# Softmax masks added on TensorE, the exponential read from PSUM with the negated maximum as bias

## The edit

Both attentions get their masks from tables of 128 x 128 that GpSimd makes once. TensorE adds a table to the score squares before the scores, in the same PSUM accumulation: by the identity, as two matmuls of 512 columns a group in layer 0 (fp32r) and two of 256 columns (high and low part) in layer 3. Entries for the other graph of the tile are -4e9, masked ones -1e9. VectorE takes the negated maximum of the whole squares from PSUM; ScalarE takes the exponential from PSUM, one instruction a square, with that maximum as bias, into the squares; VectorE sums and scales whole squares. The memsets of the squares and of the blank scores go.

```diff
+            for g in range(2):
+                r, other = (slice(NODES * h, NODES * (h + 1)) for h in (g, 1 - g))
+                link(pool.memset(far[r, r], 0.0))
+                link(pool.memset(far[r, other], -OTHER_GRAPH))
+            link(pool.tensor_scalar(masked, adj_bd, 0.0, -NEG, ALU.is_le, ALU.mult))
+            link(pool.tensor_tensor(mask0[:], far, masked, ALU.add))
...
+            link(pool.tensor_scalar(bias3[:, 0, :], masked, 1.0, None, ALU.mult))
+            link(pool.tensor_tensor(bias3[:, 1, :], masked, raw(bias3[:, 0, :]), ALU.subtract))
...
 # layer 0, GpSimd
-            for s in S:
-                pool.memset(attn_bd[s], 0.0).then_inc(bd_zero, 1)
...
-                if slot == 5:
-                    pool.memset(sc[s], -NEG).then_inc(blank_ready[s], 1)
 # layer 0, ScalarE, slot 7
-                    act.activation(sc[s], sc[s], ACT.Exp).then_inc(exp_ready[s], 1)
+                    for j in range(2 * NJ):
+                        ins = act.activation(attn_bd[s][:, j, :], squares(s)[:, j, :], ACT.Exp,
+                                             bias=sm_max[:, s, j:j + 1])
+                    ins.then_inc(exp_ready[s], 1)
 # layer 0, VectorE, slots 6 and 8
-                    for r in rows_b:
-                        c.step(dve.copy_predicated(sc[s][r], pos_bits[r].unsqueeze(1).to_broadcast(
-                            [NODES, 2 * NJ, NODES]), squares(s)[r, :, r]))
-                    c.settle()
-                    c.step(dve.tensor_reduce(sm_max[:, s, :], sc[s], AX_X, ALU.max))
-                    c.settle()
-                    c.step(dve.tensor_tensor(sc[s], sc[s], sm_max[:, s, :].unsqueeze(2).to_broadcast(full),
-                                             ALU.subtract))
+                    dve.tensor_reduce(sm_max[:, s, :], squares(s), AX_X, ALU.max, negate=True).then_inc(sc_ready[s], 1)
...
-                    c.step(dve.tensor_reduce(sm_sum[:, s, :], sc[s], AX_X, ALU.add))
+                    c.step(dve.tensor_reduce(sm_sum[:, s, :], attn_bd[s], AX_X, ALU.add))
...
-                    for r in rows_b:
-                        dve.tensor_tensor(attn_bd[s][r, :, r], sc[s][r],
-                                          sm_inv[r, s, :].unsqueeze(2).to_broadcast([NODES, 2 * NJ, NODES]),
-                                          ALU.mult).then_inc(at_ready[s], 1)
+                    dve.tensor_tensor(attn_bd[s], attn_bd[s], sm_inv[:, s, :].unsqueeze(2).to_broadcast([P, 2 * NJ, P]),
+                                      ALU.mult).then_inc(at_ready[s], 1)
 # layer 0, TensorE, slot 6
+                    for g in range(2):
+                        pe.matmul(squares(s)[:, g * NJ:(g + 1) * NJ, :], ident_r[:],
+                                  mask0[:].unsqueeze(1).to_broadcast([P, NJ, P]),
+                                  start=True, stop=False, skip_group_check=True)
...
-                                               qkT[s][f, 1, h2, q], start=True, stop=True)
+                                               qkT[s][f, 1, h2, q], start=False,
+                                               stop=n == TILES - 1 and h2 == HEADS // 2 - 1, skip_group_check=True)
 # layer 3, ScalarE, slots 4 and 7
                         ins = act.activation(qk3[s][:, m, :], feature_major(s, 0)[:, m, :], ACT.Identity,
-                                             bias=qk3_bias[:, m:m + 1])
+                                             bias=qk3_bias[:, m:m + 1], scale=1.0 if m else float(ATT3) ** -0.5)
...
-                    act.activation(at3[s], at3[s], ACT.Exp).then_inc(exp3_ready[s], 1)
+                    for n in range(TILES):
+                        ins = act.activation(bd3[s][:, n, :], token_major(s, 0, P)[:, n, :], ACT.Exp,
+                                             bias=sm_max[:, s, n:n + 1])
+                    ins.then_inc(exp3_ready[s], 1)
 # layer 3, VectorE, slot 6: L1653 to L1669 give way to
+                    dve.tensor_reduce(sm_max[:, s, 0:TILES], token_major(s, 0, P), AX_X, ALU.max, negate=True)\
+                       .then_inc(sc3_ready[s], 1)
 # layer 3, TensorE, slot 6
+                    for part in range(2):
+                        pe.matmul(token_major(s, 0, P), ident_r[:],
+                                  bias3[:, part, :].unsqueeze(1).to_broadcast([P, TILES, P]),
+                                  start=part == 0, stop=False, skip_group_check=True)
```

More of the change, by code:

```diff
@@ L40 @@
 NEG = 1e9
+OTHER_GRAPH = 4e9
 SQUARINGS = 24
@@ L157, in build_program @@
     ahatT = sb("ahatT", [P, P])
[L158 to L161, removed]
+    mask0 = ctx.enter_context(nc.sbuf_tensor("mask0", [P, P], F32R))
+    bias3 = ctx.enter_context(nc.sbuf_tensor("bias3", [P, 2, P], F32R))
+    ident_r = ctx.enter_context(nc.sbuf_tensor("ident_r", [P, P], F32R))
     parent_gamma = sb("parent_gamma", [P, 1])
@@ L398, in build_program @@
     big = sq(P)
+    masked, far = sq(P), sq(P)
     def ps0(b):
@@ L478, in _ @@
             pool.wait_ge(small_loaded, 10 * 16)
[L479 to L483, removed]
+            for g in range(2):
[4 more added lines that the diff above has]
+            link(pool.tensor_tensor(mask0[:], far, masked, ALU.add))
+            link(pool.tensor_scalar(masked, adj_bd, 0.0, -NEG, ALU.is_equal, ALU.mult))
+            link(pool.tensor_tensor(far, far, masked, ALU.add))
+            link(pool.tensor_scalar(masked, adj_bd, scal[:, 0:1], None, ALU.mult))
+            link(pool.tensor_tensor(masked, masked, far, ALU.add))
+            link(pool.tensor_scalar(bias3[:, 0, :], masked, 1.0, None, ALU.mult))
+            link(pool.tensor_tensor(bias3[:, 1, :], masked, raw(bias3[:, 0, :]), ALU.subtract))
+            link(pool.tensor_scalar(ident_r[:], ident[:], 1.0, None, ALU.mult))
+            link(pool.tensor_scalar(qk3_bias[:, 0:1], qk3_bias[:, 0:1], float(ATT3) ** -0.5, None, ALU.mult))
             link(pool.tensor_scalar(parent_gamma[:], col[:, 0:1], 0.0, scal[:, 1:2], ALU.is_gt, ALU.mult))
@@ L597, in build_program @@
     end_phase()
-    xr0, sc_words, hbuf, x1, vt, x1b, x2b = ([buf(G2) for _ in S] for _ in range(7))
+    xr0, zt_words, hbuf, x1, vt, x1b, x2b = ([buf(G2) for _ in S] for _ in range(7))
     attn_bd = [buf(HEADS * TILES, P) for _ in S]
@@ L605, in build_program @@
     y_t = x2b_t
-    sc = [v.rearrange("p (j m) -> p j m", m=NODES) for v in sc_words]
-    zT_f = [blocks_of(v) for v in sc_words]
-    pos_bits = pos_mask[:].bitcast(mybir.dt.int32)
+    zT_f = [blocks_of(v) for v in zt_words]
     fm = [w0r(2, KD, GROUP) for _ in S]
@@ L616, in up_ps @@
             "p (m n) -> p m n", m=HID0 // P)
-    (xr0_loaded, mixed, mixed_ready, product_done, turned, blank_ready, fm_hi, fm_ready,
+    (xr0_loaded, mixed, mixed_ready, product_done, turned, fm_hi, fm_ready,
      var_ready, rstd_ready, x_ready, biased_ready, qkv_done, qkv_ready, sc_done, sc_ready, exp_ready, at_ready,
      atT_ready, up_done, gelu_ready, var2_ready, rstd2_ready, y_made, yx_ready, y_ready, y_stored) = (sems(n) for n in
-                  ("xr0_loaded", "mixed", "mixed_ready", "product_done", "turned", "blank_ready",
+                  ("xr0_loaded", "mixed", "mixed_ready", "product_done", "turned",
                    "fm_hi", "fm_ready", "var_ready", "rstd_ready", "x_ready", "biased_ready",
@@ L626, in build_program @@
                    "y_stored"))
-    bd_zero = psem("bd_zero")
-    rows_b = [slice(NODES * b, NODES * (b + 1)) for b in range(2)]
     FM = 2
@@ L634, in build_program @@
         dve={1: 26, 2: 31, 3: 35, 6: 51, 8: 60, 11: 77, 12: 80, 13: 85, 15: 100, 16: 104, 17: 111},
-        pool={1: 29, 3: 45, 5: 47, 11: 78, 13: 80, 15: 104, 16: 108, 17: 119},
+        pool={1: 29, 3: 45, 11: 78, 13: 80, 15: 104, 16: 108, 17: 119},
         sp={2: 56, 4: 68, 18: 122})
@@ L737, in _ @@
         def _(dve):
-            steps = Steps(dve, "l0_dve", {1: 1 + LN_STATS, 2: LN_AFFINE, 6: 4, 8: 2, 11: 1 + LN_STATS,
+            steps = Steps(dve, "l0_dve", {1: 1 + LN_STATS, 2: LN_AFFINE, 8: 2, 11: 1 + LN_STATS,
                                           12: LN_AFFINE - 1})
@@ L741, in _ @@
             ahead(dve, var2_ready, by=2)
-            dve.wait_ge(bd_zero, STREAMS)
             def split_lo(s, count, half):
@@ L766, in stage @@
                 if slot == 6:
-                    dve.wait_ge(blank_ready[s], turn + 1)
                     dve.wait_ge(sc_done[s], turn + 1)
-                    alone(dve, waits_passed)
-                    full = [P, 2 * NJ, NODES]
-                    for r in rows_b:
-                        c.step(dve.copy_predicated(sc[s][r], pos_bits[r].unsqueeze(1).to_broadcast(
-                            [NODES, 2 * NJ, NODES]), squares(s)[r, :, r]))
-                    c.settle()
-                    c.step(dve.tensor_reduce(sm_max[:, s, :], sc[s], AX_X, ALU.max))
-                    c.settle()
-                    c.step(dve.tensor_tensor(sc[s], sc[s], sm_max[:, s, :].unsqueeze(2).to_broadcast(full),
-                                             ALU.subtract))
```

(28 more changed lines are left out.)

## The computation

```python
# layer 0, 4 heads of 64
scores = jnp.einsum('bhnd,bhmd->bhnm', q, k) / np.sqrt(hd)
scores = jnp.where(adjacency[None, None] > 0, scores, -1000000000.0)
attn = jax.nn.softmax(scores, axis=-1)
o = jnp.einsum('bhnm,bhmd->bhnd', attn, v)
...
# layer 3, one head of 128
scores = jnp.einsum('bnh,bmh->bnm', Q, K) * scale
scores = scores + parent_child_mask[None] * alpha
scores = jnp.where(neighbor_mask[None] == 0, -1000000000.0, scores)
attn = jax.nn.softmax(scores, axis=-1)
```

## The kernel as it stood

| quantity | value |
|---|---|
| median of 3 runs | 2433.43 us |
| the profiled execution | 2434.57 us, its span 2432.8 us |
| TensorE matmuls busy | 2220.7 us (91%) |
| VectorE busy | 1561.0 us (64%) |
| ScalarE busy | 1181.5 us (49%) |
| GpSimd busy | 496.7 us (20%) |
| mean granted TensorE clock | 0.979 |

### One profiled run, no edit

How to read it: one execution, slowest core, us unless ns; L and a number is a source line. 1 busy time by engine, 2 the same in 40 slices (tenths; PEclk the granted TensorE clock), 3 DMA queues, 4 the chain that set the end, 5 groups by cost and what they waited for, 6 DMA issues and landing times. The chain is left out here.

```text
span 2432.8 us, 37529 instructions
## 1 busy us (share of the span) xinstructions
PE 2220.7 (91%) x13647; PEld 1966.1 (81%) x13647; DVE 1561.0 (64%) x3053; ACT 1181.5 (49%) x2039; POOL 496.7 (20%) x937
## 2 busy tenths in 40 slices
PE   5989989999987989999999999999997997968886
PEld 4888878888877988888888889888886997956665
DVE  4898898889884554443334433444443887868887
ACT  1443443344333347644445434434433667857775
POOL 3344334434430000000000000000000220045555
PEclk9999999999998999999999999999998998989999
DMA  3110111011003210000000000000001330012211
GB/s 93 31 53 18 34 52 34 26 43 52 14 31 104 60 46 18 18 18 1 1 1 18 18 1 1 1 1 1 1 1 48 110 115 5 0 48 61 61 62 46
DMA packets 76394, 81.73 MB, mean 34 GB/s; under 512 B 6544, under 2 KB 74000, under 8 KB 75408
## 3 DMA queue, kind: packets, MB, share of 16 engines
q1 hardware_dynamic: 76304, 80.51, 10.7%
HBM read 55.33 MB, written 25.17 MB: 33 GB/s over the span
## 5 line engine op out<-in xcount | busy, mean ns | idle before, releaser
L298 PE MATMUL ps<-R 128*128 128x256 f32 (+3 forms) x8520 | 1493.0, 335 | 40.6 <-DVE R L747 17.3
L298 PEld LDWEIGHTS ps<-R 128*128 128x128 f32 x8520 | 1327.9, 190 | 189.8 <-DVE R L747 22.0
L1179 ACT ACTIVATE late_half<-ps,lstm_bias 128x512 f32<-128x512 f32 (+2 forms) x460 | 283.0, 669 | 383.3 <-PE ps L298 383.2
L340 POOL TENSOR_TENSOR ln_veps<-ln_mv,eps_tile 128x2 f32<-128x2 f32 x128 | 29.1, 227 | 1286.5 <-DVE ln_mv L323 1286.5
L822 PE MATMUL ps<-H 128*128 128x256 f32 x1024 | 237.8, 381 | 3.0 <-ACT H L729 1.7
L822 PEld LDWEIGHTS ps<-H 128*128 128x128 f32 x1024 | 188.9, 191 | 26.3 <-ACT H L703 2.0
L1214 DVE TENSOR_TENSOR late_half<-late_half 128x1024 f32<-128x1024 f32 (+2 forms) x32 | 37.6, 1176 | 186.8 <-ACT late_half L1179 186.8
L1176 ACT ACTIVATE late_half<-late_half 128x1024 f32<-128x1024 f32 (+2 forms) x66 | 68.1, 1032 | 124.4 <-DVE late_half L1219 78.5
L1216 DVE TENSOR_TENSOR late_half<-late_half 128x1024 f32<-128x1024 f32 (+2 forms) x32 | 37.6, 1176 | 132.6 <-ACT late_half L1179 132.6
L366 DVE SCALAR_TENSOR_TENSOR H<-H,ln_rstd 128x256 f32<-128x256 f32 x192 | 108.4, 606 | 6.9 <-POOL ln_rstd L333 3.2
L1223 DVE TENSOR_TENSOR H<-late_half 128x1024 f32<-128x1024 f32 (+2 forms) x34 | 45.9, 1349 | 89.2 <-ACT late_half L1179 89.2
(11 more groups left out here) (207 smaller groups left out, 3071.6 us busy)
## 6 DMA issues: line engine op xcount, KB each, us to landing
H<-in_x SPq DMA_DIRECT2D x64, 256.0 KB, 4.0
residual<-H SPq DMA_DIRECT2D x32, 256.0 KB, 2.2
H<-residual SPq DMA_DIRECT2D x32, 256.0 KB, 3.0
arena<-residual SPq DMA_DIRECT2D x32, 256.0 KB, 2.7
residual<-arena SPq DMA_DIRECT2D x32, 256.0 KB, 2.2
H_state<-residual SPq DMA_DIRECT2D x32, 256.0 KB, 2.8
out<-H_state SPq DMA_DIRECT2D x32, 256.0 KB, 2.2
arena<-in_wih SPq DMA_DIRECT2D x4, 1024.0 KB, 4.9
```

The lines of the kernel that those rows point to most:

```text
L298: mm = pe.matmul(out, lhsT(a), rhs(b), start=start and n == 0, stop=stop and n == len(PASSES) - 1)
L1179: ins = act.activation(into[q][:, m, 0:x.cols], gate_ps(q, m, x.cols), ACT.Tanh if q == TANH_G else ACT.Sigmoid, bias=lstm_bias[:, x.p - 1 ...
```

## Measured

Run time went down by 2.3%.

| | before | after |
|---|---|---|
| median of 4 runs | 2433.18 us (2431.39 to 2433.72) | 2376.36 us (2375.52 to 2377.93) |
| profiled execution / span | 2434.57 / 2432.8 us | 2375.64 / 2373.8 us |
| mean granted TensorE clock | 0.979 | 0.983 |

The ratio is 0.9769, 95% interval 0.9757 to 0.9781: the kernel is 57 us, 2.3%, faster.

What follows compares the result with a forecast made beforehand. TensorE was taken to bound layer 3 after the change and layer 0, where VectorE's waits also cost. 2433.4 us less 22 (layer 3) and 12 (layer 0) made 2399 us, range 2378 to 2421 us.

Steps and rivals of the forecast that it cites:

- layer 3 waiting for VectorE before and bounded by TensorE afterwards: Layer 3: TensorE idles 1.4 us a group, nearly all for VectorE; VectorE drops from 7.6 to about 5.3, so TensorE bounds.
- layer 3's subtraction took 1.3 us beside a GpSimd instruction: Layer 3, slot 6: the change removes 2.7 us of VectorE work a group, 1.3 of them this subtraction.
- the size of layer 3's new pace: Layer 3: a group goes from about 8.5 to 7.8 us, giving back 22 us over 32 groups.
- Layer 0 was forecast at 12 us: Layer 0: from 20.4 us a group, a net saving of 0.4 us, 12 us over 32 groups.
- Its idle time: Layer 0: TensorE idles 1.5 us a group, released by VectorE; 0.9 of it was expected to go.
- The freed VectorE time in layer 0: Layer 0: seven instructions of about 0.7 us give way to three at about 1.2, saving 1.3 us a group.
- The eight exponentials of layer 0: Layer 0: ScalarE's exponential grows from 0.6 to about 2.2 us a group, with ScalarE only 40% busy.
- The tables' making on GpSimd: Before layer 0: the tables cost GpSimd some 6 us, inside its 10.7 us wait.
- The way to a slower kernel: Layer 0: exponentials delay PSUM evictions by 1.6 us a group, 2478 us; a third, nothing won, 2444; slower by over 0.2%: 0.05.

## Looking back

### Why the prediction missed

The main cause of the measured 57 us is that one VectorE instruction a group, the subtraction of the maximum, left the engine that paced both layers. It is the part of the change that folds the maximum into the exponential's bias. With only that part made in layer 3 the kernel took 2388.2 us instead of 2430.9 (42.7 us less); with only that part made in layer 0 it took 2410.0 instead of 2431.2 (21.2 less). These two sum to 63.9 us, more than the whole change gave. The rest of the change, the masks' move to TensorE with whole squares on VectorE and ScalarE, gave nothing on top. With layer 3 changed as a whole and layer 0 left, the kernel took 2392.3 us, 4 us more than with layer 3's subtraction alone. In the traces layer 1 began at 747.3 us before, at 724.9 us with layer 0's subtraction alone gone and at 733.1 with the whole change. The two subtraction parts were not run together, and the masks' move was not run with the subtraction kept, so what it would have given by itself is not shown.

Point by point:

- The prediction had layer 3 waiting for VectorE before and bounded by TensorE afterwards. That was right. TensorE's share of busy time rose from 84% to 97%, and its 32 us of waits for VectorE, in 220 us, fell to 2 in 200 us.
- The prediction saw that layer 3's subtraction took 1.3 us beside a GpSimd instruction, and priced its removal with that. It did not see that this one standstill was the greater part of what there was to gain. With GpSimd's addition left out and VectorE's instructions all kept, the subtraction fell from a median of 1318 ns to 291, and the kernel took 30.0 us less, three quarters of the 38.6 that the whole change of layer 3 gave. The Trainium skill, page "SBUF — State Buffer", section "SBUF: two separate sides", says that a VectorE instruction with two SBUF inputs and a GpSimd one that reads SBUF exclude each other for a whole instruction. The traces agree: the subtraction has two SBUF inputs, took 0.92 to 1.32 us in the 30 groups where it ran beside GpSimd's addition and 0.29 us in the two where it did not, while VectorE's additions with one operand in PSUM ran beside the same GpSimd instruction in their usual 0.69 and 0.68 us.
- The step that failed is the size of layer 3's new pace. It was forecast at 7.8 us a group: 7.1 of TensorE's busy time, 0.26 for the mask matmuls, 0.4 of idle that stays. Measured: 7.20 us, so 22 us became 38 in the steady part, and 40.7 with the layer's ends. All three terms were too large, and the measured ones, 6.81, 0.15 and 0.23, sum to 7.19. Idle was 0.23 us (3% of 7.20). The mask matmuls cost 0.15: with them left out a group took 7.05. And 7.1 us was no floor. In the kernel before TensorE was busy 201.69 of 240 us at 8.43 us a group, which is 7.08 us. With layer 3's subtraction alone moved it was busy 202.64 of 210 us at 7.06 us a group, which is 6.81 us for the very same matmuls: busy time had waits' edges in it.
- In the timeline after the change one sees what these edges are:

```profile
2305.91 0.61 PE L1707 MATMUL ps<-H_state 128*128 128x128 f32 x4
...
2306.36 0.61 PE L1719 MATMUL ps<-H_state 128*128 128x128 f32 x4
...
2306.80 0.60 PE L1676 MATMUL ps<-ident,H_state 128*128 128x128 f32 x4
...
2307.24 0.60 PE L1683 MATMUL ps<-ident,H_state 128*128 128x128 f32 x4
```

  Four matmuls are shown 0.60 us long, but the next four start 0.44 us after their start. With work right behind, the last 0.16 us are covered. Before each wait they stand alone and count as busy. The kernel before waited 74 times in 240 us of layer 3, 2.6 times a group, and the one with the subtraction alone moved 26 times in 210 us, 0.9 a group. That is 1.7 edges of 0.16 us less, 0.28 us, where 0.27 us of busy time went. The Trainium skill, page "TensorE: Matmul & The Clock Gate", section "Step-by-step: what each phase is for", says that the drain of a matmul overlaps the fill of the next, and that an isolated one can't hide it; the trace agrees, with the 0.16 us above, as far as the profile's modelled ends of matmuls can show it.
- The two traces' spans differ by 59 us where the forecast had 34. Of the 25 us between, 19 are layer 3, 2 are layer 0, and 4 are scatter in the middle layers. The time fell only 1.6 us below the range, so that it left the range at all is partly chance; the 19 us of layer 3 are not.
- Layer 0 was forecast at 12 us and gave 14.2, but by errors that cancelled. A group took 20.07 us before, not 20.4, and 19.63 after. TensorE was busy 443.39 of 480 us before and 458.45 after. Its idle time was to fall by 0.9 us a group and fell by 0.65 (from 1.53 to 0.88). Its busy time was to grow by the 0.5 us of the two mask matmuls and grew by 0.21 (from 18.54 to 18.75). That nets 0.44 us where 0.4 was forecast, and is luck. Left out, the mask matmuls gave back 4.0 us in the trace, 0.14 a group, and nothing that the times can tell.
- The freed VectorE time in layer 0, 1.3 us forecast and 1.1 measured (422.42 of 480 us busy before, 403.96 after, so 17.66 and 16.52 us a group), was near for a mixed reason. The three new instructions take 3.9 us, not 3.6, because the scaling takes 1.46 in the mean; but the layer norm's scaling on the same engine (six a group) fell from 605 to 558 ns in the mean, which was not in the sum.
- The eight exponentials of layer 0 were sized right (2.2 us forecast; 2.16 to 2.18 measured), but a wait of VectorE for them was not in the sum: it is 0.43 us a group. The whole change's layer 0 ends 8 us behind the one with the subtraction alone gone. The mask matmuls account for 4 of these. Whether that wait or the order of the slots makes the other 4 is not shown.
- The tables' making on GpSimd, about 4 us more in the first 40 us, was hidden, as forecast, where some 6 us were expected: the first matmul of layer 0 starts at 41.4 us, against 41.7 before.
- The way to a slower kernel was that longer exponentials hold up by 1.6 us a group the evictions for which TensorE waits. It did not come about: no kernel with eight exponentials in layer 0 was slower.

### What to carry to other kernels

Before pricing a change, look for the one instruction on the pacing engine that is several times as long as its neighbours of one shape, and read what ends with it: here a standstill of 1.0 us a group, next to a GpSimd instruction, was worth 30 us, and moving the masks on top of it nothing. A subtraction ahead of an exponential can ride as its bias on ScalarE. Here that took nothing on TensorE or VectorE, and on ScalarE two exponentials of 345 ns for one of 310 in layer 3, and 2.0 us for 0.63 in layer 0; both kernels were faster. Try that part alone before moving more. And do not take TensorE's busy time in a stretch with waits for its floor: here that was 0.27 us of 7.08 too much.

### What the runs showed that was not expected

- VectorE was busy 88% both before and after layer 0's subtraction was taken away (211.47 and 210.93 of 240 us), and yet the layer shortened by just that instruction's time, 0.70 us a group for 0.69. TensorE was the busier engine there, at 92%, but in 480 us it waited 35 us for VectorE, and VectorE 23 us for TensorE. So a share of 88% did not mean that VectorE had room.
- In the kernel after, the scaling of the whole squares in layer 0 has two SBUF inputs as well. In 24 of the 32 groups it runs beside no 128x512 instruction of GpSimd and takes 1.22 or 1.23 us. In the other 8, one in each turn, it runs beside one of about 1.3 us and takes 2.02 to 2.29 us:

```profile
239.56 1.27 POOL L688 TENSOR_TENSOR H<-H 128x512 f32<-128x512 f32 x1
...
239.62 2.29 DVE L779 TENSOR_TENSOR H<-H,sm_inv 128x1024 f32<-128x1024 f32 x1
```

  So the standstill that left layer 3 with the subtraction came back in layer 0 with another instruction, 0.8 to 1.1 us in each of the 8 turns.
